# Window mixing with the group-norm chain's links at other places in the step

**Profile.** One profiled execution on the slowest core, in us unless ns is written; L12 is line 12 of the kernel. 1 busy time (PEld: TensorE's weight loads), 2 busy tenths in 40 slices (PEclk: granted clock), 3 DMA queues, 4 the chain that ended last, 5 costly groups with the idle time before them and its releaser, 6 DMA issues. The chain is left out here.

```text
span 2481.9 us, 66780 instructions
## 1 busy us (share of the span) xinstructions
PE 2359.1 (95%) x25485; PEld 1881.4 (76%) x25485; DVE 1993.8 (80%) x2653; ACT 1494.8 (60%) x1864; POOL 1098.1 (44%) x1476
## 2 busy tenths in 40 slices
PE   5999799999999999799999999999999889999998
PEld 5889687787787788577888888888888656666666
DVE  7887688788788787788888888888888688888775
ACT  5777576665566566566677667667776434443342
POOL 6722387787787787300000000000000078888887
PEclk9999899999999999899999999999999999999999
DMA  7874688988888889988888888888888777777774
GB/s 287 334 300 172 218 297 314 325 294 318 305 289 311 325 284 323 264 207 203 206 213 208 207 208 210 209 209 207 210 206 210 218 259 276 273 282 270 271 271 135
DMA packets 300877, 628.38 MB, mean 253 GB/s; under 512 B 50688, under 2 KB 252160, under 8 KB 291456
## 3 DMA queue, kind: packets, MB, share of 16 engines
q1 hardware_dynamic: 295072, 590.38, 77.4%
q10 hardware_dynamic: 4592, 31.63, 3.5%
q0 software_dynamic: 1008, 3.67, 0.4%
HBM read 327.81 MB, written 300.94 MB: 253 GB/s over the span
## 5 line engine op out<-in xcount | busy, mean ns | idle before, releaser
L1558 PE MATMUL c_ps<-dh,wh 128*128 128x512 f32 x1152 | 463.5, 402 | 15.3 <-DVE wl L1708 9.8
L1473 ACT ACTIVATE dh<-image 128x1632 fp32r<-128x1632 f32 x192 | 301.4, 1570 | 267.7 <-PE c_ps L1558 252.3
L1558 PE MATMUL c_ps<-dh,wl 128*128 128x512 f32 x1152 | 455.2, 395 | 0.0
L1558 PE MATMUL c_ps<-dl,wh 128*128 128x512 f32 x1152 | 453.5, 394 | 1.6 <-issue 1.6
L1917 POOL TENSOR_TENSOR ql<-image,qh 128x1024 fp32r<-128x1024 f32 x1 | 2.4, 2356 | 964.4 <-DVE ql L2148 964.4
L1666 DVE TENSOR_TENSOR dl<-image,dh 128x1632 fp32r<-128x1632 f32 x192 | 356.3, 1856 | 74.0 <-ACT dh L1473 74.0
L1128 PE MATMUL o_ps<-xh,wqh 128*128 128x512 f32 x768 | 320.0, 417 | 10.8 <-issue 6.7
L1905 POOL TENSOR_TENSOR ql<-image,qh 128x1024 fp32r<-128x1024 f32 x126 | 301.4, 2422 | 9.0 <-ACT qh L1936 9.0
L1128 PE MATMUL o_ps<-xl,wqh 128*128 128x512 f32 x768 | 303.8, 396 | 0.0
L1128 PE MATMUL o_ps<-xh,wql 128*128 128x512 f32 x768 | 302.5, 394 | 0.0
L1558 PEld LDWEIGHTS c_ps<-dh,wh 128*128 128x128 f32 x1152 | 217.5, 189 | 68.2 <-DVE wl L1708 9.9
(11 more groups left out here) (212 smaller groups left out, 5164.4 us busy)
## 6 DMA issues: line engine op xcount, KB each, us to landing
qkv_scratch<-stage SPq DMA_DIRECT2D x384, 408.0 KB, 4.1
image<-qkv_scratch SPq DMA_DIRECT2D x189, 816.0 KB, 6.3
yq_scratch<-qy SPq DMA_DIRECT2D x64, 512.0 KB, 6.7
image<-qr_scratch SPq DMA_DIRECT2D x128, 256.0 KB, 6.2
image<-yq_scratch SPq DMA_DIRECT2D x128, 256.0 KB, 5.4
ox<-x_scratch SPq DMA_DIRECT2D x8, 4096.0 KB, 15.4
qr_scratch<-qs SPq DMA_DIRECT2D x126, 256.0 KB, 3.0
out<-ox SPq DMA_DIRECT2D x7, 4096.0 KB, 12.7
```

The source lines that it names most:

```text
L1473: act.activation(dh[kind][:, :], raw[kind], ACT.Copy).then_inc(hi_ready, 1)
L1558: last = pe.matmul(c_ps[:, m, :], w[hp][:, kind, part, o:o + P], cells[:, :, HALF * dy:HALF * dy + HALF * NB], start=(k == 0), stop=(k == 5))
```

**Timings so far.**

- median of 3 runs: 2485.61 us (2483.74 to 2488.34)
- profiled execution, its own time: 2483.67 us
- its span in the profile: 2481.9 us
- mean granted TensorE clock: 0.988
- busy: PE, DVE, ACT, POOL: 2359.1, 1993.8, 1494.8, 1098.1 us
- from 34.3 us to 261 us (mixing steps): PE, DVE, ACT, POOL busy: 206.19, 183.98, 174.46, 101.42 of 226.7 us

**Computes.**

```python
def _gn(v, G=32, eps=1e-05):
    g = v.reshape(B_, G, C_ // G, H_, W_)
    m = jnp.mean(g, axis=(2, 3, 4), keepdims=True)
    s = jnp.var(g, axis=(2, 3, 4), keepdims=True)
    return ((g - m) / jnp.sqrt(s + eps)).reshape(v.shape)

def _L0_conv_ref(x, w, b):   # windows of 8 x 8, shifted by 4, 16 heads of 16 channels
    x = pad(transpose(x, (0, 2, 3, 1)))
    xw = windows(x)                                  # (windows, 16 heads, 64 places, 16)
    y = jnp.einsum('nhjd,hij->nhid', xw, w) + b[None, :, :, None]
    return cut_and_transpose_back(y)

x = x + _L0_conv_ref(_gn(x), L0_conv_w, L0_conv_b)
x = x + _L1_conv_ref(_gn(x), ...)    # 1x1 and 5x5 convolutions, linear attention, projection
```

**Patch.** The group means are taken between the second and the third quad, into bank 6; the variances after all four quads, into bank 0. TensorE waits for the centred squares before the fourth quad. ScalarE's root stands before the four fills. VectorE aggregates the next chain's statistics in the step ahead, behind its first add-back; in steps without a chain it takes all its pieces before the add-backs, in steps with one it takes five of them between the links of the chain. The projections' chain gets the mean in an SBUF tile, which adds a copy of 2 values for each partition and image.

```diff
--- before.py
+++ after.py
@@ -112,7 +112,8 @@
     return last
 
 
-def norm_scale(dve, chain, b, T, mv, bst, stat_ps, sem, mean=None, normal_done=None):
+def norm_scale(dve, chain, b, T, mv, bst, stat_ps, sem, mean=None, normal_done=None, var_ps=None):
+    var_ps = stat_ps[:, 2:4] if var_ps is None else var_ps
     group_mean = stat_ps[:, 0:2] if mean is None else mean[:, :]
 
     def moments():
@@ -131,7 +132,7 @@
 
     def variance():
         dve.wait_ge(sem["group_sum"], 2 * b + 2)
-        dve.tensor_scalar(T["ve"][:, :], stat_ps[:, 2:4], GN_EPS, None, ALU.add).then_inc(sem["var"], 1)
+        dve.tensor_scalar(T["ve"][:, :], var_ps, GN_EPS, None, ALU.add).then_inc(sem["var"], 1)
 
     def scale():
         dve.wait_ge(sem["std"], b + 1)
@@ -154,7 +155,8 @@
 CONST_STEPS = 7 + NPH
 
 
-def norm_group_sums(pe, b, T, mv, stat_ps, gavg, sem):
+def norm_group_sums(pe, b, T, mv, stat_ps, gavg, sem, var_ps=None):
+    var_ps = stat_ps[:, 2:4] if var_ps is None else var_ps
 
     def means():
         pe.wait_ge(sem["moments"], 2 * b + 1)
@@ -162,7 +164,7 @@
 
     def variances():
         pe.wait_ge(sem["moments"], 2 * b + 2)
-        pe.matmul(stat_ps[:, 2:4], gavg[:, :], T["vc"][:, :], start=True, stop=True).then_inc(sem["group_sum"], 1)
+        pe.matmul(var_ps, gavg[:, :], T["vc"][:, :], start=True, stop=True).then_inc(sem["group_sum"], 1)
     return means, variances
 
 
@@ -202,6 +204,7 @@
     K["wq_loaded"] = ctx.enter_context(nc.semaphore("wq_loaded"))
 
     K["p_mv"] = sb("pmv", [P, CT, 2])
+    K["p_mean"] = sb("pmean", [P, CT])
     K["p_norm"] = norm_tiles(sb, lambda name: ctx.enter_context(nc.semaphore(name)), "p")
 
     K["images"] = [sb(f"image{i}", [P, CT, H * W]) for i in range(2)]
@@ -285,10 +288,11 @@
 
         def norm_of(b):
 
-            return (0, K["p_norm"][0], K["p_mv"], K["p_norm"][1], None) if b == B else (b, T, mv, ns, mean)
+            return (0, K["p_norm"][0], K["p_mv"], K["p_norm"][1], K["p_mean"]) if b == B else (b, T, mv, ns, mean)
 
         ps = psum("mix_ps", [P, 8, 512])
-        stat_ps = ps[:, 0, 0:4]
+
+        stat_ps, var_ps = ps[:, 6, 0:2], ps[:, 0, 2:4]
 
         w_loaded, b_loaded, b_ready = sem("w_loaded"), sem("b_loaded"), sem("b_ready")
         b_turned = sem("b_turned")
@@ -485,11 +489,11 @@
                 for k, half in BY_ACT:
                     add_bias(s, k, half)
                 image = chain_at(b, g)
+                if image is not None and image < B:
+                    norm_std(act, image, T, ns)
                 if s + 1 < len(STEPS):
                     for f in range(FILLS):
                         fill(s + 1, f)
-                        if f == 1 and image is not None and image < B:
-                            norm_std(act, image, T, ns)
                 if s + 2 < len(STEPS):
                     normal_slots(*STEPS[s + 2])
             norm_std(act, 0, K["p_norm"][0], K["p_norm"][1])
@@ -500,7 +504,7 @@
 
             def links(b):
                 image, Tn, mvn, nsn, _ = norm_of(b)
-                return norm_group_sums(pe, image, Tn, mvn, stat_ps, K["gavg"], nsn)
+                return norm_group_sums(pe, image, Tn, mvn, stat_ps, K["gavg"], nsn, var_ps)
 
             pe.wait_ge(K["const_done"], CONST_STEPS)
             for link in links(0):
@@ -536,11 +540,16 @@
                                             K["ident"][:, :])
                 last.then_inc(t_full, 1)
 
-            def mix(s):
+            def mix(s, means, image):
 
                 b, g = STEPS[s]
                 pe.wait_ge(t_taken, N_T * (s + 1))
                 for k in range(QUADS):
+                    if k == 2 and means:
+                        at_least(pe, k_taken, N_K * s)
+                        means()
+                    if k == QUADS - 1 and means:
+                        pe.wait_ge(norm_of(image)[3]["moments"], 2 * norm_of(image)[0] + 2)
                     if k == 2:
                         at_least(pe, k_taken, N_K * s)
                     for j in range(2):
@@ -577,18 +586,15 @@
             pe.wait_ge(w_masked, 1)
             pe.wait_ge(b_ready, 1)
             for s, (b, g) in enumerate(STEPS):
-                mix(s)
                 image = chain_at(b, g)
                 more = s + 1 < len(STEPS)
                 means, variances = links(image) if image is not None else (None, None)
-                if means:
+                mix(s, means, image)
+                if variances:
                     pe.wait_ge(m_taken, len(BY_DVE) * s + 1)
-                    means()
+                    variances()
                 if more:
                     turn(s + 1, 0)
-                if variances:
-                    variances()
-                if more:
                     if image is not None:
                         pe.wait_ge(ns["var"], image + 1)
                     turn(s + 1, 1)
@@ -631,7 +637,7 @@
                         dve.wait_ge(xn_ready, GROUPS * b)
                         dve.wait_ge(edge_ready, GROUPS * b)
                 start, centre, variance, scale = norm_scale(dve, Chain(dve, nsn["chain"]), image, Tn, mvn, bst, stat_ps, nsn,
-                                                            mean_n, normal_done)
+                                                            mean_n, normal_done, var_ps)
 
                 def begin():
                     dve.wait_ge(counted, GROUPS * (b + 1))
@@ -671,6 +677,7 @@
             for g in range(GROUPS):
                 for _ in moments(1, g):
                     pass
+            chain_of(1)[0]()
             dve.wait_ge(b_ready, 1)
 
             def add_bias(s, k, half):
@@ -711,24 +718,30 @@
                 elif (b, g) == (B - 1, 0):
                     pieces = moments(B, 1)
                 image = chain_at(b, g)
-                if image is not None:
-                    begin, centre, variance, scale = chain_of(image)
-                    begin()
+                ahead = image is None and s + 1 < len(STEPS) and chain_at(*STEPS[s + 1]) is not None
                 at_least(dve, k_full, N_K * s)
-                for k, half in BY_DVE:
-                    add_bias(s, k, half)
-                if image is not None:
+                add_bias(s, *BY_DVE[0])
+                if image is None:
+                    add_bias(s, *BY_DVE[1])
+                    for _ in pieces:
+                        pass
+                else:
+                    _, centre, variance, scale = chain_of(image)
                     centre()
-                for _ in range(2):
+                    add_bias(s, *BY_DVE[1])
                     next(pieces, None)
-                if image is not None:
                     variance()
-                next(pieces, None)
-                if image is not None:
+                    for _ in range(2):
+                        next(pieces, None)
                     scale()
+                    for _ in range(2):
+                        next(pieces, None)
                 for n in range(BACKS):
                     add_back(s, n)
-                    next(pieces, None)
+                    if n == 0 and ahead:
+                        chain_of(chain_at(*STEPS[s + 1]))[0]()
+                    if n < 2:
+                        next(pieces, None)
                 for _ in pieces:
                     pass
 
@@ -1263,7 +1276,8 @@
                     b = 2 * i + par
                     nxt = not (last_body and par == 1)
                     npar, ni = (1, i) if par == 0 else (0, i + 1)
-                    gather, centre, variance, scale = norm_scale(dve, Chain(dve, ns["chain"]), b + 1, T, mv, bst, stat_ps, ns)
+                    gather, centre, variance, scale = norm_scale(dve, Chain(dve, ns["chain"]), b + 1, T, mv, bst, stat_ps, ns,
+                                                                K["p_mean"])
 
                     def value(n, u):
                         g = NCH * b + n
```

**Estimate beforehand.** Mixing, about the first 260 us, was taken as bounded by TensorE with VectorE close behind. Upper-half steps 12.0, loads -3.5, last step +0.5 made 9 us off 2485.6: 2477 us, range 2471 to 2485.

**Outcome.** Change in run time: -0.27%.

| | before | changed |
|---|---|---|
| median | 2487.45 us (12 runs, 2483.74 to 2493.28) | 2480.82 us (12 runs, 2473.74 to 2486.06) |
| ratio, 95% interval | | 0.9973 (0.9962 to 0.9984) |
| profiled execution: time, span | 2483.67, 2481.9 us | 2483.38, 2481.6 us |
| mean granted TensorE clock of it | 0.988 | 0.986 |
| end of mixing (start of the projections) in the trace | 261.10 us | 253.01 us |

A forecast was written before the change was run, and what follows sets the result against it.

The forecast's parts named there:

- A full upper-half step of 13.2 us, 1.75 less: Mixing steps with a norm chain: laying the rows' durations in the new order gives about 13.2 us instead of 14.96.
- Seven such steps, 12 us: Mixing: the gain per step, 1.75 us, counted for all seven upper-half steps that carry a norm chain, 12 us.
- Aggregation ahead takes 0.60 us off where VectorE is late: Upper-half mixing steps: aggregating the next chain's statistics a step earlier spares VectorE 0.60 us at its late point.
- Means inside the quads and variances behind all close three gaps: Upper-half steps: TensorE's gaps before the third quad, around the group means and before the second turn close; all gaps, 2.8 us.
- Loads take back 3.5 us, 0.7 in each of five steps: Mixing: store plus reload of a buffer need 16.0 us, the new order leaves about 15.6; 0.7 us lost in five steps.
- The last step gives 0.5 us: Last mixing step: its norm chain gains perhaps 0.5 us.
- strongest way to the other side: Mixing: reloads overlapping stores land some 2 us later, VectorE holds TensorE about 3 us in ten steps; near 2500 us, slower 0.06.

**Why the prediction came out near.**

**The main cause** of the shorter time is the place of ScalarE's root, the square root in the norm chain. It had stood behind two fills, and VectorE idled 1.73 us for it while TensorE's last transpose back waited for VectorE's add-back. With the root ahead of the fills and nothing else changed the kernel took 2479.57 us, 0.9968 of before (0.9954 to 0.9982), as fast as with the whole change (2480.82 us, 0.9973, 0.9962 to 0.9984), and mixing was 6.15 of 8.56 us shorter. With the root alone put back into the changed kernel, a full upper-half step took 15.17 us instead of 13.34 (14.96 before) and the kernel 2499.78 us in its one run; mixing grew by 16.3 us, of which 5.6 fell in two stretches with a granted clock of 0.50 and 1.1 in the last step, whose tail had 0.79. ScalarE's list holds the root back even though its input is ready long before: in the kernel before the input was ready at 184.60 us and the root ran at 186.71, behind both fills. The Trainium skill says that ScalarE's queue is strictly first in, first out ("PSUM — Partial Sum Buffer", Engine vs sequencer instructions), and the traces agree.

The prediction gave 2477 us, 2471 to 2485, and faster. The time lies in the range. It took 9 us off the median of the first three runs of the kernel before, 2485.6 us; the median of twelve was 2487.45, so of the 3.8 us between 2477 and 2480.82, 1.8 are the base and the rest is the gain, 6.6 us instead of 9. Of its terms:

- **A full upper-half step of 13.2 us, 1.75 less.** Measured 13.34 to 13.42, 1.61 to 1.69 less. The path was the right one: root, scale, pieces, two add-backs, then the last transpose back, which still waits 0.72 us. Three of the five pieces ahead of the first add-back are done before the root comes and cost nothing; two stand behind the scale.
- **Seven such steps, 12 us.** Five of that kind and a sixth without statistics gave 9.9 us. The first gave 0.07: it had only 14.15 us to begin with, its group means waited 0.67 us for an aggregation that stood right in front, and five pieces instead of three came ahead of its first add-back. With the root moved alone that step took 12.88 us, so the rest of the change cost it 1.2 us.
- **Aggregation ahead takes 0.60 us off where VectorE is late.** This step failed. With the aggregation put back full upper-half steps grew by 0.16 to 0.27 us, not 0.6: VectorE then still waits 0.51 us for the root, so what stands ahead of the root is hidden behind ScalarE's bias. The first step grew by 0.55 us.
- **Means inside the quads and variances behind all close three gaps.** They do, but with TensorE's links (means and variances) behind the quads again the full steps grew by only about 0.15 us each, and the first became 0.37 us shorter. Mixing grew by 0.96 us in all, as much as one lower-half step that waited for a load (14.39 us instead of 13.41).
- **Loads take back 3.5 us, 0.7 in each of five steps.** The size and the place were off: 1.04 us, in the lower halves of images 1 and 3. VectorE did wait 4.4 us for loads, mostly where it had time; what got longer was a stall of TensorE in its own list (0.70 to 1.20 us and 0.39 to 0.66). It got longer with the root moved alone too (1.33 and 0.93 us; steps of 15.07 and 14.63), so the new order of the pieces is not needed for it. With the reloads cut to one row the stalls and both excesses went, 2.7 us of mixing. In all ten stalls inside the quads, of five traces, TensorE went on 1.2 to 1.5 us after a transfer of 16,384 bytes of kind "instruction" had landed. Two traces have no stall at these places: with short reloads these transfers landed 2.7 us and more before TensorE came there, with the root put back about 1.7 us and more. So what waited was in all likelihood the supply of instructions, its transfer late in the midst of the stores and reloads; no run of its own isolates it. The Trainium skill says that an engine's instruction memory is refilled by DMA in 16 KiB blocks ("Runtime: NRT & Kernel Launch", Instruction fetch mechanics), and calls the cost mostly hidden; the transfers have that size, and of some thirty in the mixing of the changed kernel two showed as stalls of over 0.5 us.
- **The last step gives 0.5 us.** It lost 0.91: with the group means between them its quads ended 7.08 us into the step instead of 6.16, and ScalarE's last bias 8.82 instead of 7.90. With the links behind the quads again it ended at 7.91.
- **Not foreseen:** the step (7, upper), without a chain, became 0.57 us shorter (11.82 us). It was so too with the links behind the quads again, and not with the root moved alone (12.39), so it comes with VectorE's new order.

So the sum of 9 us stands beside 8.56 measured within mixing, but in part by luck, through terms that offset each other: 2 us too much for the steps, 2.5 us too much taken back for loads, 1.4 us too much for the last step, 0.57 us left out. Of mixing's 8.1 us at its end the medians show 6.6. Their interval, 4.0 to 9.5 us, contains both, so it is open whether the 1.5 us was lost in the later phases. The added copy of the mean there is no cause that the trace shows: no instruction waits for the values that come after it.

The prediction's strongest way to the other side, VectorE held by late reloads in ten steps, did not come. It appeared once, in the kernel with TensorE's links put back: a lower-half step of 14.39 us instead of 13.41, behind a load that VectorE waited 1.5 us for.

**What to carry to other kernels.**

When several engines run fixed lists, look first for a tiny instruction that stands behind large ones in a list although its input is ready, and whose reader idles on the path: moving one 0.2 us root past two 1 us fills made the kernel as fast as the whole reordering did, and was 6.15 of its 8.56 us in mixing. Work that stands ahead of such a wait is hidden in it, so taking it away brings nothing until the wait is gone. Count first and last repetitions by themselves: they had other gaps than the steady ones, and a reordering that helps the steady step cost 0.9 to 1.2 us in each of them.

**What the runs showed of the hardware.**

- The run-to-run spread of this kernel goes with the granted TensorE clock: the 12 runs of the changed kernel lie from 2473.74 us (mean clock 0.989) to 2484.75 (0.984) and 2486.06 (0.986), more than the change is worth. A mark inside a stretch with granted clock 1.00 repeats far better: the undisturbed lower-half steps took 13.41 or 13.42 us in nearly every trace.
- At the very end of mixing, where TensorE is half idle, the granted clock differs from trace to trace: 0.76 with the root moved alone, 0.78 with the links behind the quads, 0.79 with the root put back, 0.80 with the aggregation put back, against 0.94 in the kernel before and 1.00 in the changed one and with short reloads. That is a mix of the two levels, 2.4 and 1.2 GHz. With the links behind the quads TensorE had been busy for 6.76 of the 7.6 us ahead; in the tail its busy time rose from 4.12 us (32 records, clock 1.00) to 5.60 (34 records, 0.78), which hid most of the 0.9 us that the last step had otherwise regained. A last step is therefore a poor place to price a change in.
- In one trace, with the root put back, the clock fell to 0.50 in the middle of mixing, from 49.1 to 55.9 and from 137.9 to 144.7 us, each time during a wait of TensorE of 0.76 us that followed one of about 1.65 us. It made 192 products 1.9 us longer. Other steps of that trace had the same waits at 1.00.
- TensorE can stall 0.3 to 1.3 us inside a run of products that wait for nobody, at the same two places of mixing in five traces of seven. Each time it went on 1.2 to 1.5 us after a transfer of 16,384 bytes of kind "instruction" had landed, which had started 2.4 us or more into the step, among stores and reloads that kept the DMA engines full (106.4% by the profile's sum in one). Where the same transfer started 1.06 us into the step, with the reloads cut, there was no stall.
